# Graph attention and routed experts: x in two layouts, maxima by chunks, scores summed in PSUM, values stationary

## The edit

The whole kernel is rewritten around the same stages. The host hands in x in two layouts, features first (`xt`) and nodes first (`xp`), and the output is stored nodes first. The first norm is folded in: a centred weight projects the turned x, and 1/std is the scale of the eviction. Maxima are taken in chunks of 8 batches, two batches per reduction, while later chunks are projected. In the attention the Relu is written back to PSUM and the other score matmuls add onto it, with no addition on VectorE. The attend has the values stationary, 32 array columns per head, and the probabilities moving; a second set of four matmuls forms the row sums; the result is copied to SBUF and turned back for each pair of batches. In the experts b1 is folded into the centred W1, and one Gelu covers both experts. Most loops are unrolled.

```diff
@@ layer norm and projection @@
-  transpose(PS, slot_a, ident)                       # after (x - mean) * rstd
-  matmul(PS, slot_b, wx)                             # after an eviction of the transpose
+  matmul(PS[..], batches(xtr[:, (c + 1) % 3, :], (2 * u + k) % CH), wc)
+  activation(WH[..], PS[..], ACT.Identity, scale=rstd1[:, b:b + 1])
@@ maxima @@
-  tensor_reduce(mx[:, at(b, HEADS)], PS[:, k, :], AX.X, ALU.max)
+  tensor_reduce(mx[:, u * 2 * HEADS:(u + 1) * 2 * HEADS], PS[:, bank:bank + 2, :], AX.X, ALU.max)
+  for m in range(NCH + 3):                           # TensorE
+      if m < NCH: project(m)
+      if m in FOLD_AT: fold(FOLD_AT.index(m))
+      if 0 <= m - 1 < NCH: turn_scores(m - 1)
+      if 0 <= m - 2 < NCH: bounds(m - 2)
+      if m >= 3: turn_maxima(m - 3)
@@ attention @@
-  activation(lre[:, k % 2, :], PS[:, k % 2, :], ACT.Relu, scale=1 / ALPHA - 1)
-  tensor_tensor(dif[:, k % 2, :], lre[:, k % 2, :], PS[:, 2 + k % 2, :], ALU.add)
-  activation(prb[..], dif[..], ACT.Exp, scale=ALPHA)
+  activation(PS[:, b % 4, :], PS[:, b % 4, :], ACT.Relu, scale=1.0 / ALPHA - 1)
+  matmul(PS[:, b % 4, :], mask4[:, 0:P], ident4, start=False, stop=False)
+  matmul(PS[:, b % 4, :], LX[..], ROWS[..], start=False, stop=True)
+  activation(prb[:, b % 4, :], PS[:, b % 4, :], ACT.Exp, scale=ALPHA)
 def attend(b):
-  for h in range(HEADS):
-      matmul(PS[:, bank, o:o + 64], prb[:, k % 2, h * P:h * P + P], WH[:, bass.ds(b * WHC + h * COLS, 64)])
+  for h in range(HEADS):
+      matmul(PS[h * HS:h * HS + HS, bank, k * P:k * P + P], WH[:, at:at + HS],
+             prb[:, b % 4, h * P:h * P + P], start=k == 0, stop=True)
+  for h in range(HEADS):
+      matmul(PS[h * HS:h * HS + HS, bank, 2 * P:3 * P], count[:, k, :],
+             prb[:, b % 4, h * P:h * P + P], start=False, stop=True)
+def keep_raw(u):  tensor_copy(raw[:, u % 2, :], PS[:, (4, 7)[u % 2], 0:3 * P])          # VectorE
+def turn_back(u):
+  for k in range(3):
+      transpose(PS[:, 5, k * P:k * P + P], raw[:, u % 2, k * P:k * P + P], ident)
@@ turned copy of z, for a group @@
-  activation(WH[..], PS[..P columns], ACT.Identity, accum_out=zsum[..])    # 4 times
+  activation(zt_group(g), PS[:, 6, :], ACT.Identity)                       # once
+  tensor_reduce(zsum[:, g * GRP:(g + 1) * GRP], zt_group(g), AX.X, ALU.add)   # VectorE
@@ experts @@
-  activation(hid(k)[:, m * P:m * P + P], PS[..], ACT.Gelu, bias=w1s[..])   # 4 per batch
+  activation(prb[:, k, :], PS[:, k, :], ACT.Gelu)                          # 1 per batch
```

More of the change, by code:

```diff
@@ L33 @@
 HEADS, HS = 4, 32
-COLS = HS + 2
-WHC = HEADS * COLS
-AVW = 64
+PC = HS + 2
+WC = PC
+WHC = HEADS * WC
 PARTS = 3
 GRP = 4
+CH = 8
 EPS = 1e-5
@@ L83, in gat_moe_kernel @@
         sel_ej = sb("sel_ej", [P, P], BF16)
[L84 to L88, removed]
+        wc = sb("wc", [P, HEADS * PC])
+        st1 = sb("st1", [P, 2, CH * 6])
+        vt = sb("vt", [P, 4, CH])
+        rstd1 = sb("rstd1", [P, NB])
+        neg_half = sb("neg_half", [P, CH])
+        rest = sb("rest", [P, 2 * ROWN])
+        parts1 = sb("parts1", [P, 2, 2, PARTS, ROWN], BF16)
@@ new lines, in gat_moe_kernel @@
+        raw = sb("raw", [P, 2, 3 * P])
+        rec = sb("rec", [P, 2, 2 * HEADS])
+        prb = sb("prb", [P, 4, 512])
+        bufs = sb("bufs", [P, 8, 512])
+        hn, hexp, upart, zs = (bufs[:, 2 * n:2 * n + 2, :] for n in range(4))
+        onehotf, selectf, abc = bufs[:, 0, :], bufs[:, 1, 0:P], bufs[:, 1, 2 * P:4 * P]
+        wa, onehot = bufs[:, 2, 0:2 * P], bufs[:, 2, 2 * P:4 * P].bitcast(BF16)
+        adji, maskf = bufs[:, 3, 0:P].bitcast(I32), bufs[:, 3, P:2 * P]
+        wx = bufs[:, 3, 2 * P:2 * P + HEADS * PC]
@@ L156, in gat_moe_kernel @@
-        consts, chain, wx_ready, ones_set = sem("consts"), sem("chain"), sem("wx_ready"), sem("ones_set")
-        lx_zeroed, zero_set = sem("lx_zeroed"), sem("zero_set")
-        b1_turned, b1_laid = sem("b1_turned"), sem("b1_laid")
+        fst = sb("fst", [P, 2, GRP * 6])
+        fmv = sb("fmv", [P, 2, GRP * 2])
+        frs = sb("frs", [P, 2, GRP])
+        r0, r1, rr, yy = (bufs[:, 2 * n:2 * n + 2, :] for n in range(4))
+        xb = xtr[:, 2, :].rearrange("p (q c) -> p q c", q=2)
+        LXF = LX[:, 0:4 * 512].bitcast(F32)
@@ new lines, in gat_moe_kernel @@
+        oo = LXF.rearrange("p (q c) -> p q c", q=2)
+        PS = ctx.enter_context(nc.psum_tensor("PS", [P, 8, 512], F32))
+        ld_k, ld_w, ld_adj = sem("ld_k"), sem("ld_w"), sem("ld_adj")
+        ld_1, ld_2, ld_f = sem("ld_1"), sem("ld_2"), sem("ld_f")
+        ld_x, ld_xt, ej_out, em_out, rows_ej, rows_ei, lx_ej, rows_em = (
+            [sem(f"{n}{c}") for c in range(NCH)]
+            for n in ("ld_x", "ld_xt", "ej_out", "em_out", "rows_ej", "rows_ei", "lx_ej", "rows_em"))
+        zeroed, hot_cast, hot_laid, consts, chain = (sem(n) for n in ("zeroed", "hot_cast", "hot_laid", "consts", "chain"))
@@ L162, in gat_moe_kernel @@
[L162 to L175, removed]
@@ L189, in wait, with batches, group, zt_group @@
             eng.wait_ge(s, n)
[L191 to L227, removed]
+        def batches(tile, b, count=1):
+            return tile[:, b * P:(b + count) * P]
+        def group(tile, g):
+            return tile[:, g * 512:(g + 1) * 512]
+        def zt_group(g):
+            return WH[:, g * GRP * WHC:(g + 1) * GRP * WHC].rearrange("p (b c) -> p b c", c=WHC)[:, :, 0:P]
+        def heads(c, lo, hi):
+            return WH[:, c * CH * WHC:(c + 1) * CH * WHC].rearrange("p (n c) -> p n c", c=WC)[:, :, lo:hi]
         def experts(engine, at_token, count):
@@ L238, in y_of, with turn_bank @@
             return PS[:, 4 + 2 * q + k // 2, ((k % 2) * 2 + j) * P:((k % 2) * 2 + j + 1) * P]
[L240 to L249, removed]
+        def turn_bank():
+            return PS[:, 7, :].bitcast(BF16)
         block = ctx.enter_context(nc.Block())
@@ new lines, in load, with load_turned @@
+            def load(c):
+                cols = slice(c * CH * P, (c + 1) * CH * P)
+                sp.dma_start(X[:, cols], xp[:, cols]).then_inc(ld_x[c], 16)
+            def load_turned(c):
+                wait(sp, a_wh, CH // 2 * (c - 2))
+                sp.dma_start(xtr[:, (c + 1) % 3, :], xt[:, c * CH * P:(c + 1) * CH * P]).then_inc(ld_xt[c], 16)
+            load(0)
+            load_turned(0)
+            sp.dma_start(adji, adj).then_inc(ld_adj, 16)
+            load(1)
+            load_turned(1)
@@ new lines, in _ @@
+            load_turned(2)
+            sp.dma_start(W1R, w1).then_inc(ld_1, 16)
+            sp.dma_start(b1r, b1).then_inc(ld_1, 16)
+            sp.dma_start(wrt[:, :], wr).then_inc(ld_1, 16)
+            sp.wait_ge(hot_cast, 1)
+            sp.wait_ge(zeroed, 4)
+            hot = onehot[R_HOT:R_HOT + HOTS, :].unsqueeze(1).to_broadcast([HOTS, NB, 512])
+            sp.dma_start(ROWS[R_HOT:R_HOT + HOTS, :].rearrange("p (b c) -> p b c", c=512), hot).then_inc(hot_laid, 16)
+            for r in (R_EI, R_MAX):
+                one = onehot[r:r + PARTS, 0:P].unsqueeze(1).to_broadcast([PARTS, NB, P])
+                sp.dma_start(LX[r:r + PARTS, :].rearrange("p (b c) -> p b c", c=P), one).then_inc(hot_laid, 16)
@@ L305, in _ @@
+            for c in range(2, NCH):
+                load(c)
             sp.dma_start(brb[:, :], br.partition_broadcast(NB)).then_inc(ld_f, 16)
@@ new lines, in _, with inverse_std @@
+            pool.wait_ge(p_ones, 1)
+            for k in range(2):
+                nc.gpsimd.memset(count[:, k, k:k + 1], 1.0).then_inc(p_ones, 1)
+            pool.wait_ge(nh_set, 1)
+            def inverse_std(c):
+                pool.wait_ge(a_st, CH * (c + 1))
+                wait(pool, a_kept, CH * c)
+                s = st1[:, c % 2, :].rearrange("p (b s) -> p b s", s=6)
+                dif, sq, tot, var = (vt[:, n, :] for n in range(4))
+                link(tt(dif, s[:, :, 1], s[:, :, 4], ALU.subtract))
+                tt(tot, s[:, :, 2], s[:, :, 5], ALU.add).then_inc(p_link, 1)
+                linked[0] += 1
+                link(tt(sq, dif, dif, ALU.mult))
+                ts(tot, tot, 1.0 / P, EPS, ALU.mult, ALU.add).then_inc(p_link, 1)
+                linked[0] += 1
+                link(ts(sq, sq, 0.25, None, ALU.mult))
+                link(tt(var, sq, tot, ALU.add))
+                tt(rstd1[:, c * CH:(c + 1) * CH], var, neg_half[:, :], ALU.pow).then_inc(a_rstd, 1)
@@ new lines, in score_parts @@
+            def score_parts(c):
+                pool.wait_ge(a_kept, CH * (c + 1))
+                wait(pool, s_turned, c - 1)
+                e = heads(c, HS, HS + 2)
+                r = rest[:, :].rearrange("p (n v) -> p n v", v=2)
+                part = lambda p: parts1[:, c % 2, :, p, :].rearrange("p v n -> p n v")
+                link(copy(part(0), e))
+                link(tt(r, e, part(0), ALU.subtract))
+                link(copy(part(1), r))
+                tt(part(2), r, part(1), ALU.subtract).then_inc(s_parts, 1)
@@ new lines, in max_parts @@
+            def max_parts(c):
```

(312 more changed lines are left out.)

856 lines of the change are left out of this document (238 added, 618 removed).

## The program it belongs to

```python
# x (64,128,128), adj (128,128); 4 heads of 32; 8 experts, 128 -> 256 -> 128, two of them for each batch
xn = layernorm(x)
Wh = einsum('bnf,hfd->bhnd', xn, W)
e  = ei[:, :, :, None] + ej[:, :, None, :]     # ei, ej: Wh times the two halves of a
e  = where(e > 0, e, 0.2 * e)
e  = where(adj > 0, e, -9e15)
h  = einsum('bhij,bhjd->bhid', softmax(e), Wh)
x  = x + elu(h, heads side by side)
z  = layernorm(x)
rw = softmax(mean(z over tokens) @ Wr + br)    # scaled by capacity, softmax again, top 2, softmax
y_e = gelu(z @ W1[e] + b1[e]) @ W2[e] + b2[e]
out = x + (layernorm(sum of w_e y_e over the top 2 + z) * gamma + beta)
```

## Baseline

| | |
|---|---|
| time, median of 3 runs | 367.08 us (366.76 to 368.21) |
| span of the profiled execution | 364.4 us |
| busy PE, DVE, ACT, POOL | 296.8, 294.5, 247.2, 217.3 us |
| chain that ended last, by engine | PE 56%, DVE 15%, issue 9%, ACT 8% |

### One profiled run, no edit

One profiled execution on the slowest core, in us unless ns is written; L12 is line 12 of the kernel. 1 busy time (PEld: TensorE's weight loads), 2 busy tenths in 40 slices (PEclk: granted clock), 3 DMA queues, 4 the chain that ended last, 5 costly groups with the idle time before them and its releaser, 6 DMA issues.

```text
span 364.4 us, 9318 instructions
## 1 busy us (share of the span) xinstructions
PE 296.8 (81%) x2146; PEld 240.0 (66%) x2147; DVE 294.5 (81%) x974; ACT 247.2 (68%) x746; POOL 217.3 (60%) x290
## 2 busy tenths in 40 slices
PE   0375879999999998899989743999999999999800
PEld 0364762312688776777767622999999999999800
DVE  6787749999679887888878974049999999999995
ACT  5388670000688788777887545799999999999400
POOL 7677541080726766567656850077777778777781
PEclk9999899999999999999999755799999999999965
DMA  7994420201010000000610000091111112011112
GB/s 221 290 426 102 53 49 3 43 2 43 0 41 6 1 3 0 0 0 0 208 39 0 1 0 3 27 405 63 32 33 29 29 29 57 29 29 29 32 54 58
DMA packets 22495, 22.48 MB, mean 62 GB/s; under 512 B 5983, under 2 KB 19895, under 8 KB 22071
## 3 DMA queue, kind: packets, MB, share of 16 engines
q1 hardware_dynamic: 22041, 21.83, 20.3%
q10 hardware_dynamic: 432, 0.39, 0.4%
HBM read 12.28 MB, written 4.82 MB: 47 GB/s over the span
## 4 chain that ended last, share of the span: by engine, by line
PE 56%; DVE 15%; issue 9%; ACT 8%; POOL 3%; DMA 2%; ACTq 1%; DVEq 1%; POOLq 1%; SPq 0%
PE PS L1082 17%; PE PS L1105 16%; PE PS L985 8%; PE PS L965 5%; ACT WH L875 3%; PE PS L966 3%; ACT prb L860 2%; DVE dif L619 2%; POOL rstd L340 2%; PE PS L1020 2%; DVE stats L514 2%; DVE slot_b L643 2%; PE PS L1026 2%; PE PS L1025 2%; DMA ROWS<-em_dram 2%
## 5 line engine op out<-in xcount | busy, mean ns | idle before, releaser
L985 PEld LDWEIGHTS PS<-WH,prb 128*128 128x128 f32 x512 | 65.9, 194 | 21.4 <-issue 12.9
L985 PE MATMUL PS<-WH,prb 128*128 (+1 forms) x512 | 66.4, 273 | 9.7 <-ACT prb L860 9.6
L1082 PE MATMUL PS<-WH,ROWS 128*128 (+1 forms) x512 | 70.4, 282 | 2.1 <-ACT ROWS L893 2.1
L1082 PEld LDWEIGHTS PS<-WH,ROWS 128*128 128x128 f32 x512 | 64.6, 198 | 2.6 <-issue 2.3
L619 DVE TENSOR_TENSOR dif<-lre,PS 128x512 f32<-128x512 f32 x64 | 43.7, 683 | 16.9 <-ACT lre L855 16.4
L855 ACT ACTIVATE lre<-PS 128x512 f32<-128x512 f32 x64 | 38.7, 605 | 24.9 <-PE PS L1020 22.2
L340 POOL TENSOR_TENSOR rstd<-rstd,neg_half 128x4 f32<-128x4 f32 x48 | 50.6, 1054 | 4.0
L893 ACT ACTIVATE ROWS<-LM 128x258 f32 x128 | 47.5, 434 | 0.9 <-issue 0.8
L754 DVE SCALAR_TENSOR_TENSOR dif<-slot_b,mv,gammab 128x128 f32<-128x128 f32 x64 | 40.3, 688 | 5.0 <-POOL rstd L340 5.0
L860 ACT ACTIVATE prb<-dif 128x512 f32<-128x512 f32 x64 | 40.8, 637 | 2.0 <-DVE dif L619 1.9
L571 DVE TENSOR_REDUCE mx<-PS 128x512 f32 (+1 forms) x64 | 38.4, 678 | 3.5 <-PE PS L966 3.5
(11 more groups left out here) (140 smaller groups left out, 591.5 us busy)
## 6 DMA issues: line engine op xcount, KB each, us to landing
out<-elu SPq DMA_DIRECT2D x16, 256.0 KB, 2.3
ROWS<-mix_dram SPq DMA_DIRECT2D x1, 3072.0 KB, 13.2
LX<-ROWS SPq DMA_DIRECT2D x1, 2048.0 KB, 15.9
LM<-ROWS SPq DMA_DIRECT2D x1, 2048.0 KB, 13.5
LM<-in_L_ffn_W SPq DMA_DIRECT2D x1, 1024.0 KB
ROWS<-in_L_ffn_W SPq DMA_DIRECT2D x2, 512.0 KB
ROWS<-mix_dram SPq DMA_DIRECT2D x2, 512.0 KB, 4.5
ROWS<-prb SPq DMA_DIRECT2D x1, 768.0 KB
```

Of the source, the lines that this page charges most:

```text
L985: last = nc.tensor.matmul(PS[:, bank, o:o + AVW], prb[:, k % 2, h * P:h * P + P], v, start=True, stop=True)
L1082: last = nc.tensor.matmul(PS[:, k, m * P:m * P + P], w1s[:, q, k, j, c * P:c * P + P], zt, start=True, stop=True)
```

## Measured

Slower: a run takes 12.7% more time than it did.

| | before | after |
|---|---|---|
| time, median of 4 runs | 367.5 us | 414.5 us (413.59 to 415.15) |
| ratio to before | 1 | 1.127 (1.123 to 1.130) |
| span of the profiled execution | 364.4 us | 411.8 us |
| first and last reduction of the maxima | 54.1, 91.8 us | 45.0, 147.1 us |
| first score matmul of the attention | 91.8 us | 151.5 us |

What follows compares the result with a forecast made beforehand. The prediction took TensorE to set the pace in attention and experts, and VectorE's maxima to weigh on the front. From 367 us, experts -2, front -8, attention +13 and end chain +2 gave 372 us, between 340 and 412.

Steps and rivals of the forecast that it cites:

- both signs under it: Front and attention: the prediction had 8 us gained in the front and 13 us lost in the attention.
- the front 8 us shorter: Front part: interleaving projections and maxima by chunks lets the attention start near 84 us, 8 us gained.
- the attention 13 us longer: Attention: TensorE needs 2.0 us a batch, 128 us for 64, against about 115 us before; 13 us lost.
- at about 7 to 8 us a chunk the attention starts near 84 us: Front part: chunk pace claimed despite added memsets, DMA round trips and GpSimd chains; it gave the 8 us gain.
- the four heads overlap while the two passes of one head do not: Attend on TensorE: assumed for its sixteen matmul records, giving 1.0 us a batch; no row showed 32-column matmuls.
- nine slots of 112 ns: Attend on TensorE: claimed time of the sixteen records of values and row sums, 1.0 us a batch.
- 128 us: Attention: 64 batches at 2.0 us of TensorE, from attend, three score matmuls and two and a half transposes.
- The prediction's rival: Attention: heads overlap fully, ScalarE bounds it at 1.54 us a batch, 99 us; kernel near 343 us; no separate chance given.
- The rival's own terms for ScalarE: Attention: ScalarE's work a batch, 0.61, 0.64 and a fourth of two 0.63 us operations, put at about 1.54 us.
- The experts were priced at -2 us: Experts: matmuls stay and TensorE still sets the pace, so only 2 us come off.
- ScalarE's relief: Experts: ScalarE gets one Gelu instead of four, while TensorE still sets the pace; only 2 us taken off.
- The chain behind the attention: End of the attention: a longer chain there adds 2 us.

## Looking back

### Why the prediction was wrong

The prediction was 372 us, between 340 and 412, with slower at a chance of 0.52. The kernel took 414.5 us, ratio 1.127 (1.123 to 1.130): the direction held, the size did not, and the right direction was luck, because both signs under it were wrong. The forecast had the front 8 us shorter and the attention 13 us longer; measured, the front became 59.7 us longer and the attention 10.8 us shorter.

**The main cause: a ring of in-order engines in the chunked front.** The step that failed was "at about 7 to 8 us a chunk the attention starts near 84 us". The prediction gave no working for that figure, and no term for one engine waiting for another. Measured, a chunk took 14.1 us, and the attention started at 151.5 us, 59.7 us later than before. In every engine the work of two to four chunks is interleaved in one fixed order. GpSimd's next 1/std stood behind its splitting of the maxima; VectorE's next statistics stood behind the maxima; the eviction, the projection, the bounds (the masked scores whose maxima are taken) and the next maxima each waited for the one before. So the durations add up along the ring: in the trace 4.7 us of maxima, 2.3 of splitting (or 2.8 of issue and statistics on the other arm), 3.3 for 1/std, 0.65 of eviction, 2.2 of projection, 1.5 for turned scores and bounds, 14.65 us with the small waits between. This is shown: with the handling of the maxima (splitting, turning, eviction, store) one chunk later alone the kernel took 410.2 us, with the statistics one chunk earlier alone 416.5 us, and with both 371.2 us, at 7.6 us a chunk and with the same operations. The figure of 7 to 8 us a chunk was met only by the kernel with the ring opened; the prediction had not traced the dependences through the program order of the engines. The ring held TensorE idle for up to 6.8 us at a time ahead of a projection, the granted clock fell to 0.80 on average, and the slower matmuls lengthened each turn by an estimated 1.4 us. With the interleaving undone and everything else kept the kernel took 390.5 us.

**The start of the front.** The prediction did not price it. Eight chunks at 7 to 8 us end near 84 us only if the first begins at some 20 to 28 us; the first reduction came at 45.0 us. So even with the ring opened, at 7.6 us a chunk, the attention started at 105.4 us, 13.6 us later than before the change. In the chain of the kernel after, the way to the first bounds is two clears on VectorE (3.47 us each), DMA issues on SyncE from 10.1 to 30.5 us, and the first round trip of scores through DRAM, 12.1 us. Spreading the loads of x over the chunk loop took only 1.7 us off that and nothing off the time (414.5 us).

**The attend.** The prediction assumed that the four heads overlap while the two passes of one head do not, and put a batch at nine slots of 112 ns, 1.0 us. The assumption fits the trace; the nine slots do not follow from it, since two passes for the values and two for the row sums are four slots, 0.45 us. The chain of the kernel after, inside the attention, has the eight records of the values (L858, four heads in two passes) and the eight of the row sums (L861) between the score matmuls (L837, L844, L846):

```profile
242.91 0.35 PE PS L858 x8
243.26 0.22 PE PS L861 x8
243.48 0.32 PE PS L837
243.80 0.22 PE PS L844
244.02 0.22 PE PS L846
244.24 0.36 PE PS L858 x8
244.59 0.22 PE PS L861 x8
```

Sixteen records take 0.57 us, not the 1.0 us of the sum. The attention fell from 109.5 to 98.7 us, 1.54 us a batch, where the sum had 128 us; no run took its several changes apart. The prediction's rival, heads that overlap fully with ScalarE as the bound at 1.54 us a batch and 343 us in all, has this stretch's length, but by chance: the engine that bounds it is still TensorE, busy for all of the 98.7 us, while ScalarE was busy for 78.7. (The rival's own terms for ScalarE, 0.61, 0.64 and a fourth of twice 0.63, give 1.57 and not 1.54.) Its 343 us failed with the front.

The Trainium skill says that different tiles execute in parallel and that a change of tiling mode drains TensorE (TensorEngine Tiling (Array Packing), Key Properties). The trace agrees with the first: the eight records of four heads take 0.22 us, as long as two records of 112 ns one after the other. It fits the second: the first group after a change takes 0.35 to 0.36 us where the second takes 0.22, and the first score matmul after it 0.32 where the next takes 0.22. No run isolated that, so the drain as the cause is not shown.

**The smaller terms.** The experts were priced at -2 us and gave -0.1 us: TensorE was busy in all of 116.3 us, and ScalarE's relief (108.7 to 83.0 us) stayed off the path, as argued. The chain behind the attention was priced at +2 us; that stretch, with the router, grew by 5.6. The tail, not priced, shrank by 7.0 us; VectorE's multiplication by gamma takes 360 ns instead of 706 in the middle of the experts. What made it faster was not tried, and that it is what shortened the tail is not shown.

### What to carry to other kernels

When stages of several chunks are interleaved over in-order engines, walk the loop once before counting busy time: from a stage, to what stands behind it on its engine, to who waits for that, until the same stage of the next chunk. If the walk closes within one chunk, the distance is the sum of its steps, and opening it needs every arm moved. Here two arms closed it; moving either by one chunk was worth at most 4 us, moving both 43. A stretch in which no engine is busy for more than some 60% of the time, and each waits for another engine rather than for a transfer, was the sign of the ring here.

### What the runs showed of the hardware

- f32 matmuls with 32 stationary columns that write to four different groups of 32 partitions overlap: eight records of 128 moving columns take 0.22 us in the attention, about 27 ns each, where eight with 128 stationary columns take 0.89 us in the experts.
- The granted clock in the front was 0.80 on average, between its levels 0.50 (1.2 GHz) and 1.00 (2.4 GHz), with TensorE busy for 65.3 of 108.5 us. It was 1.00 throughout when the same work stood in 62.4 us, busy for 51.9; eight records of the projection took 2.18 us at 0.50 and 1.26 us at 1.00.
